# Two fused attention and FFN layers on eight cores: the order of the first stages on four engines, and where the weight scaling runs

## Chip, cores and metric

One Trainium2 chip, all eight NeuronCores of it. Each core runs the same program on its own inputs, and the cores exchange nothing. The metric is the device time in microseconds of the slowest core, as the median of several executions.

## What is computed

The input x has 8 rows of 128 tokens with 128 features, and a context of 8 x 128 tokens with 96 features goes with it. Two layers follow, each an attention step and an FFN step with a residual. Only the first half of layer 0 and the start of its FFN bear on the change:

```python
# layer 0, attention step: cosine similarity of two projections, added to x (128 visual x 128 text tokens)
v = einsum('bsd,hd->bsh', layernorm(x), Wv) + bv        # 64 features
t = einsum('bsd,hd->bsh', ctx, Wt) + bt
x = x + einsum('bih,bjh->bij', v, t) / maximum(|v| * |t|, 1e-8)

# layer 0, FFN step: quantised. Three weights of 128 x 384, each rounded in blocks of 32
s  = maximum(max(abs(w_block)) / 7, 1e-12)
wq = clip(round(w_block / s), -8, 7) * s
# the activations are rounded on a scale that is the maximum over the whole tensor, of all 8 rows

# layer 1: 8-head cross attention over the context, then a mixture of 8 experts, top 2
```

The scale of the activations is global over the 8 rows, so every core computes layer 0 up to the quantised products for all rows, rotated so that its own row is row 0, and the rest for its own row alone.

## The kernel before

The program is written per engine by hand. Each engine has one list of instructions in the order in which the code issues them, and every dependence is a semaphore: `x.wait_ge(s, n)` holds an engine's whole list until the semaphore `s` has reached n. Nothing schedules or reorders.

The names in the first 30 us, on which the change works:

- The loads go out on SyncE's queue in the order x (two halves), `ctxT` (the context, transposed), `wf` (the three FFN weights), `watt`, `small1`, `ctx`, `w1`, `w2`. `small0` (projections and biases of layer 0) goes out on ScalarE's queue.
- VectorE takes the statistics of the 8 rows (L774, L778, L780), in two halves of 4 rows. GpSimd (Pool) makes the reciprocal deviation with a power (`rstd_pow`, L227), and VectorE normalises the 8 rows into `xn` (L783).
- TensorE first runs fill matmuls on a tile of ones, which serve only to keep its clock up (`keep_clock_up`, L307, counts in `WARM`). Then it projects the text tokens (L319, needs `ctxT`), sums the squares of the text projection (`squared_norms(tsq...)`, L331), transposes the 8 normalised rows (`turn_tokens`, L325), projects them (`visual`, L339), sums their squares (L331), spreads the text norms over rows (`text_rows`, L346) and multiplies (`dot_products`, L356). Behind that stand products of the layer-1 weights (L385, L390), the transposes of the rounded FFN weights (`turn_weights`, L397), fill, the transposes of the second layer norm (L419), and the quantised products (L434 to L438).
- ScalarE squares the text projection (`tsq`, L619), copies it with its bias (`tT`, L620), copies the transposed rows (`xnT`, L623), squares the visual projection (`vsq`, L630), and scales the text norms into `cosr` (L642, eight instructions, one for each row).
- VectorE takes the text norms out of PSUM (`take_text_norms`, L812), takes the largest value of each block of all three weights and makes scale and reciprocal of it (L833, L835, L836), takes the visual projection and norms (L824, L818), and rounds the weights to integers (`round_weights`, L829: a write as int16 rounds). Then come the cosines (L848), their addition to the residual `xs` (L854) and the statistics again. All of this is in halves of four rows, `cosines(0)`, `add_cosines(0)`, `cosines(1)`, `add_cosines(1)`.
- Each FFN weight w = 0, 1, 2 takes one path over three engines: division by its scale on Pool (`over_scale`, L245), rounding on VectorE (L829), conversion back to float on ScalarE (`weights_back`, L635), multiplication by its scale on Pool (`back_to_scale`, L262), transposes on TensorE (L397).
- Pool makes the norm powers (`norm_pow`, L233) in its list too, and after the last `back_to_scale` it writes constants that layer 1 needs (L271 to L274) and splits the context into a high and a low part (L279 to L283).

Of the kernel before, what the change touches and what calls it, by code (L numbers as in the profile page):

```python
# [14 lines left out]
def xattn_ffn_two_layers(nc, x, ctxT_in, ctx_in, small0_in, small1_in, wf_in, watt_in, w1_in, w2_in, out):  # L15
# [4 lines left out]
    P, NB, D = x.shape  # L20
    C = ctx_in.shape[2]
# [3 lines left out]
    BLK = 32  # L25
# [21 lines left out]
    with es:  # L47
# [132 lines left out]
        WARM = {"first loads": 20, "token rows": 3, "second layer norm": (8, 2), "token integers": 7, "up scale": 24,  # L180
# [10 lines left out]
        def half(t, h):  # L191
            return t[:, h * HB:(h + 1) * HB, :]

# [19 lines left out]
        def _(pool):  # L213
# [9 lines left out]
            def rstd_pow(k):  # L223

                b = slice(k % 2 * HB, (k % 2 + 1) * HB) if k < 4 else slice(0, 1)
                pool.wait_ge(var_ready, k + 1)
                g.tensor_tensor(out=rstd[:, b], in0=var_eps[:, b], in1=minus_half[:, b], op=ALU.pow).then_inc(rstd_ready, 1)  # L227

            def norm_pow(k):

                i, b = (0, slice(0, NB)) if k == 0 else (1, slice((k - 1) * HB, k * HB))
                pool.wait_ge(nsq_ready, k + 1)
                g.tensor_tensor(out=rn[:, i, b], in0=nsq[:, i, b], in1=minus_half[:, b], op=ALU.pow).then_inc(rn_ready, 1)  # L233

            def per_block(t, w):
                n = FC0 * NBLK
                return t[:, w * n:(w + 1) * n].rearrange("p (n o) -> p n o", o=1).to_broadcast([P, n, BLK])

            def blocks(t, w):
                return t[:, w * FC0:(w + 1) * FC0, :].rearrange("p c (n k) -> p (c n) k", k=BLK)  # L240

            def over_scale(w):

                pool.wait_ge(wscale_ready, 1)
                g.tensor_tensor(out=blocks(wf, w), in0=blocks(wf, w), in1=per_block(wf_rs, w), op=ALU.mult  # L245
                                ).then_inc(wn_ready, 1)

            g.memset(base_e[:, :], E1)
            g.memset(amax[:, 0, 2:3], SCALE_MIN * QMAX).then_inc(guard0, 1)
            g.iota(iota_i[:, :], [[1, NE]], base=0, channel_multiplier=0)  # L250
            rstd_pow(0)
            rstd_pow(1)
            norm_pow(0)
            over_scale(0)
            norm_pow(1)
            norm_pow(2)
            over_scale(1)
            over_scale(2)

            def back_to_scale(w):  # L260
                pool.wait_ge(wi_ready, w + 1)
                g.tensor_tensor(out=blocks(wf, w), in0=blocks(wf, w), in1=per_block(wf_s, w), op=ALU.mult  # L262
                                ).then_inc(wq_ready, 1)
            back_to_scale(0)
            back_to_scale(1)
            rstd_pow(2)
# [3 lines left out]

            g.tensor_copy(ident_r[:, :], ident[:, :])  # L271
            g.memset(max_cols[:, :, :].bitcast(fp32), 0.0)
            g.memset(ctx_hi[:, :, C:CW].bitcast(fp32), 1.0)
            g.memset(ctx_lo[:, :, C:CW].bitcast(fp32), 0.0).then_inc(late_const, 1)  # L274
            pool.wait_ge(ld["ctx"], 16)
            pool.wait_ge(ld["ctxT"], 16)

            pool.wait_ge(xqT_lo_ready, 2)
            g.tensor_copy(ctxT_hi[0:C, :], ctxT[:, :]).then_inc(ctx_step, 1)  # L279
# [21 lines left out]
        def _(pe):  # L301
# [58 lines left out]
            keep_clock_up(7, WARM["token rows"])  # L360
# [3 lines left out]
            turn_tokens(0)  # L364
            turn_tokens(1)
            visual(0)
            visual(1)

            for g in range(2):
                pe.wait_ge(vsq_ready, g + 1)  # L370
                squared_norms(vsq, range(2 * g, 2 * g + 2), 2 + g)
            pe.wait_ge(t_ready, 1)
            pe.wait_ge(nsq_ready, 1)
            for g in range(2):
                text_rows(g)
            for g in range(2):
                dot_products(g)
# [231 lines left out]
        def _(act):  # L609
# [10 lines left out]
            af(tT[:, :], ps[:, 0, :], ACT.Identity, bias=s0("bt", P)).then_inc(t_ready, 1)  # L620
# [16 lines left out]
            weights_back(0)  # L637
            for b in range(NB):
                if b % HB == 0:
                    act.wait_ge(rt_ps, b // HB + 1)  # L640
                    act.wait_ge(rn_ready, 2 + b // HB)
                af(cosr[:, b, :], ps[:, 6 + b // HB, (b % HB) * P:(b % HB + 1) * P], ACT.Copy, scale=rn[:, 1, b:b + 1]  # L642
                   ).then_inc(cosr_ready, 1)
# [116 lines left out]
        def _(dve):  # L760
# [65 lines left out]
            def round_weights(w):  # L826

                dve.wait_ge(wn_ready, w + 1)
                return v.tensor_scalar(wf_i[:, w * FC0:(w + 1) * FC0, :], wf[:, w * FC0:(w + 1) * FC0, :], WMAX, -WMAX - 1.0,  # L829
                                       ALU.min, ALU.max).then_inc(wi_rounded, 1)  # L830
            take_text_norms()
            dve.wait_ge(ld["wf"], 16)
            link(v.tensor_reduce(wf_s[:, :], wf[:, :, :].rearrange("p c (n k) -> p (c n) k", k=BLK), AX.X, ALU.max,  # L833
                                 apply_absolute_value=True))
            link(v.tensor_scalar(wf_s[:, :], wf_s[:, :], 1.0 / WMAX, SCALE_MIN, ALU.mult, ALU.max))  # L835
            v.reciprocal(wf_rs[:, :], wf_s[:, :]).then_inc(wscale_ready, 1)  # L836
            take_visual(0)
            take_norms(0)
            take_visual(1)
            take_norms(1)  # L840

# [17 lines left out]
            round_weights(0)  # L859
            cosines(0)  # L860
            round_weights(1)
# [279 lines left out]
```

## Time and profile before

| | |
|---|---|
| median of 3 executions | 121.85 us (121.82 to 123.06) |
| the profiled execution | 121.5 us |
| its span, slowest core (core 2) | 119.7 us |
| spans of the 8 cores | 117.7 to 119.7 us |
| TensorE matmul busy | 107.7 us, 90% |
| VectorE busy | 82.6 us, 69% |
| ScalarE busy | 62.7 us, 52% |
| Pool busy | 25.2 us, 21% |

The time of an execution holds 1.8 us beside the span of its slowest core. Busy time of TensorE includes the fill matmuls. The profile has a trace of each core; where no core is named below it is core 2.

### The profile page before, as it was taken

To read this page: it belongs to the slowest core of one execution; us is meant where nothing else is said; L and a number is where in the kernel's file an instruction comes from. 1 tells how busy PE (TensorE), PEld (TensorE's weight loads), DVE (VectorE), ACT (ScalarE), POOL (GpSimd) and SP (SyncE) were. 2 spreads that over 40 slices of the span, in tenths; PEclk is the share of its full clock that TensorE was granted. 3 is DMA by queue.
4 is the path that set the end of the run, shared out by engine and by line. 5 is a ranking of instruction groups with operands and counts; after the bars stand their busy time and mean duration, and the time that the engine had idled before them with its cause. 6 is when DMAs were issued, how large, how long until landed. Compare 5 with 4: busy or idle time off the path is not lost.

```text
span 119.7 us, 1922 instructions; the slowest of 8 cores (117.7 to 119.7 us)
## 1 busy us (share of the span) xinstructions
PE 107.7 (90%) x711; PEld 92.0 (77%) x711; DVE 82.6 (69%) x222; ACT 62.7 (52%) x128; POOL 25.2 (21%) x39
## 2 busy tenths in 40 slices
PE   5999899674899999997779999999999988999991
PEld 5987599663678899896657666777778677999991
DVE  5892828899999999899735948975866775352211
ACT  5004675610647899996005249477463720765650
POOL 3060897353069200000034400000000001100000
PEclk9999999999999999999999995999999999999999
DMA  3999899994000000000000000000000000000000
GB/s 96 216 342 284 273 347 328 345 337 159 5 0 5 3 0 0 0 5 0 0 0 0 3 0 0 5 0 0 0 0 0 0 0 0 5 0 0 0 0 22
DMA packets 1560, 8.32 MB, mean 70 GB/s; under 512 B 176, under 2 KB 560, under 8 KB 1168
## 3 DMA queue, kind: packets, MB, share of 16 engines
q1 hardware_dynamic: 1408, 8.15, 22.0%
q8 instruction: 5, 0.08, 0.3%
q10 hardware_dynamic: 144, 0.07, 0.2%
q14 instruction: 3, 0.02, 0.1%
HBM read 8.15 MB, written 0.07 MB: 69 GB/s over the span
## 4 chain that ended last, share of the span: by engine, by line
PE 57%; DVE 21%; ACT 14%; issue 4%; POOL 1%; DVEq 0%; ACTq 0%; POOLq 0%
PE ps L307 7%; PE ps L580 6%; PE ps L588 6%; DVE max_cols L1012 4%; PE ps L519 3%; PE ps L520 3%; PE ps L521 3%; ACT uq_abs L696 3%; PE ps L510 3%; ACT act L676 3%; DVE xn L783 3%; PE ps L511 3%; ACT gq_abs L672 3%; PE ps L512 3%; PE ps L476 3%
## 5 line engine op out<-in xcount | busy, mean ns | idle before, releaser
L307 PE MATMUL ps<-ones 128*128 128x128 f32 x252 | 32.9, 290 | 1.2 <-POOL minus_half L218 1.2
L307 PEld LDWEIGHTS ps<-ones 128*128 128x128 f32 x252 | 31.8, 206 | 2.2 <-POOL minus_half L218 1.2
L227 POOL TENSOR_TENSOR rstd<-var_eps,minus_half 128x4 f32<-128x4 f32 (+1 forms) x6 | 5.2, 873 | 60.3 <-DVE var_eps L780 60.3
L1021 DVE TENSOR_TENSOR P_lo<-E,P_hi 128x512 fp32r<-128x512 f32 x16 | 11.0, 690 | 4.9 <-ACT P_hi L741 4.5
L739 ACT ACTIVATE E<-ps 128x512 f32<-128x512 f32 x16 | 9.7, 604 | 8.7 <-PE ps L512 7.8
L1012 DVE TENSOR_REDUCE max_cols<-ps 128x1 fp32r<-128x1024 f32 x8 | 9.4, 1219 | 3.2 <-PE ps L476 3.1
L756 ACT ACTIVATE hid<-ps,small 128x128 f32<-128x128 f32 x32 | 9.1, 369 | 4.4 <-PE ps L580 4.4
L580 PE MATMUL ps<-x4T,w 128*128 128x128 f32 x64 | 8.7, 279 | 0.4 <-ACT x4T L749 0.4
L1081 DVE SCALAR_TENSOR_TENSOR xs<-ps,gates,xs 128x128 f32<-128x128 f32 x8 | 2.8, 351 | 8.6 <-PE ps L588 8.6
L580 PEld LDWEIGHTS ps<-x4T,w 128*128 128x128 f32 x64 | 7.8, 192 | 0.7 <-ACT x4T L749 0.6
L588 PE MATMUL ps<-w,hid 128*128 128x128 f32 x64 | 8.3, 275 | 0.0
L916 DVE TENSOR_REDUCE amax<-ps 128x1 f32<-128x512 f32 x12 | 8.0, 686 | 0.0
L588 PEld LDWEIGHTS ps<-w,hid 128*128 128x128 f32 x64 | 7.7, 192 | 0.0
L783 DVE TENSOR_SCALAR xn<-xs,mv,rstd 128x128 f32<-128x128 f32 x18 | 5.7, 413 | 1.5 <-POOL rstd L227 1.3
L519 PE MATMUL ps<-P_hi,ctx_hi 128*97 128x512 f32 x16 | 6.6, 413 | 0.0
L520 PE MATMUL ps<-P_hi,ctx_lo 128*97 128x512 f32 x16 | 6.4, 398 | 0.0
L521 PE MATMUL ps<-P_lo,ctx_hi 128*97 128x512 f32 x16 | 6.3, 394 | 0.0
L476 PE MATMUL ps<-ctxT_hi,qT_hi 96*128 96x512 f32 x16 | 5.9, 464 | 0.3
L510 PE MATMUL ps<-qT_hi,ctxT_hi 97*128 97x512 f32 x13 | 5.6, 432 | 0.0
L741 ACT ACTIVATE P_hi<-ps 128x512 fp32r<-128x512 f32 x9 | 5.5, 608 | 0.0
L511 PE MATMUL ps<-qT_lo,ctxT_hi 96*128 96x512 f32 x13 | 5.4, 415 | 0.0
L512 PE MATMUL ps<-qT_hi,ctxT_lo 96*128 96x512 f32 x13 | 5.3, 410 | 0.0
(187 smaller groups left out, 206.2 us busy)
## 6 DMA issues: line engine op xcount, KB each, us to landing
w<-w_dram SPq DMA_DIRECT2D x2, 2048.0 KB, 23.3
watt<-watt_dram SPq DMA_DIRECT2D x1, 1792.0 KB, 13.3
wf<-wf_dram SPq DMA_DIRECT2D x1, 576.0 KB, 7.5
xs<-x_dram SPq DMA_DIRECT2D x2, 256.0 KB, 3.8
ctxT<-ctxT_dram SPq DMA_DIRECT2D x1, 384.0 KB, 5.7
ctx<-ctx_dram SPq DMA_DIRECT2D x1, 384.0 KB, 14.3
small<-small_dram SPq DMA_DIRECT2D x1, 152.0 KB, 13.7
small<-small_dram ACTq DMA_DIRECT2D x1, 65.0 KB, 3.7
```

The source lines that it names most:

```text
L307: mm(ps[:, bank, 0:P], ones[:, :], ones[:, :], start=True, stop=True)
L476: i = mm(ps[:, MAX_BANKS[hd % 2] + k, :], qT_hi[0:C, hd * P:(hd + 1) * P], ctxT_hi[0:C, cols(k)], start=True, stop=True)
L510: mm(o, ctxT_hi[:, k], qT_hi[:, cols(u)], start=True, stop=False)
L519: mm(o, ctx_hi[:, t, :], P_hi[:, t, :], start=(t == 0), stop=False)
L520: mm(o, ctx_lo[:, t, :], P_hi[:, t, :], start=False, stop=False)
L521: mm(o, ctx_hi[:, t, :], P_lo[:, t, :], start=False, stop=(t == NB - 1)).then_inc(pv_ps, 1)
L580: mm(ps[:, HID_BANKS[n % len(HID_BANKS)], 0:P], w1[:, e, c * P:(c + 1) * P], x4T[:, :], start=True, stop=True).then_inc(hid_ps, 1)
L588: i = mm(ps[:, Y_BANKS[e % len(Y_BANKS)], 0:D], hid[:, e, c, :], w2[:, e, c, :], start=(c == 0), stop=(c == FC1 - 1))
L739: i = af(E[:, t, :], o, ACT.Exp, scale=SM_SCALE)
L783: return v.tensor_scalar(xn[:, b, :], xs[:, b, :], mv[:, b, 0:1], rstd[:, b:b + 1], ALU.subtract, ALU.mult)
L1012: v.tensor_reduce(max_cols[:, hd, C:CW], ps[:, MAX_BANKS[hd % 2]:MAX_BANKS[hd % 2] + 2, :], AX.XY, ALU.max, negate=True).then_inc(max_read ...
L1021: v.tensor_tensor(P_lo[:, t, :], E[:, t, :], P_hi[:, t, :].bitcast(fp32), ALU.subtract).then_inc(lo_dve, 1)
```

## The change

It edits the first 25 us of the program, with the later parts left as they are:

1. TensorE: 15 fill matmuls instead of 20 before the text projection, none instead of 3 behind it. The tokens are turned right behind the text projection, ahead of the text norms. The text rows of the second half are spread behind the dot products instead of ahead. The fill around the second layer norm's transposes is 4 and 4 instead of 8 and 2.
2. ScalarE: `tT` is made on VectorE instead. The conversion of weight 0 stands behind the first four `cosr` instructions instead of ahead of all eight.
3. VectorE: makes `tT`; takes the block scales in three thirds, between other steps, instead of in one piece; divides weights 0 and 1 by their scales and rounds both ahead of `cosines(0)`. The rounding of weight 1 used to stand between `cosines(0)` and `add_cosines(0)`.
4. Pool: the late constants and the copy `ctxT_hi` are moved to its start, the copy between the second `rstd_pow` and the first `norm_pow`. Two of the three divisions are gone. `rstd_pow(2)` stands ahead of `back_to_scale(1)` instead of behind it.

```diff
-        WARM = {"first loads": 20, "token rows": 3, "second layer norm": (8, 2), "token integers": 7, "up scale": 24,
+        WARM = {"first loads": 15, "second layer norm": (4, 4), "token integers": 7, "up scale": 24,
...
 Pool
             g.iota(iota_i[:, :], [[1, NE]], base=0, channel_multiplier=0)
+            pool.wait_ge(const_ready, 1)
+            g.tensor_copy(ident_r[:, :], ident[:, :])
+            g.memset(max_cols[:, :, :].bitcast(fp32), 0.0)
+            g.memset(ctx_hi[:, :, C:CW].bitcast(fp32), 1.0)
+            g.memset(ctx_lo[:, :, C:CW].bitcast(fp32), 0.0).then_inc(late_const, 1)
             rstd_pow(0)
             rstd_pow(1)
+            pool.wait_ge(ld["ctxT"], 16)
+            g.tensor_copy(ctxT_hi[0:C, :], ctxT[:, :]).then_inc(ctx_step, 1)
             norm_pow(0)
-            over_scale(0)
             norm_pow(1)
             norm_pow(2)
-            over_scale(1)
-            over_scale(2)
+            pool.wait_ge(wscale_ready, 3)
+            pool.wait_ge(wn_ready, 2)
+            g.tensor_tensor(out=blocks(wf, 2), in0=blocks(wf, 2), in1=per_block(wf_rs, 2), op=ALU.mult).then_inc(wn_ready, 1)
...
             back_to_scale(0)
+            rstd_pow(2)
             back_to_scale(1)
-            rstd_pow(2)
             rstd_pow(3)
             back_to_scale(2)
...
 TensorE
             pe.wait_ge(const_ready, 1)
-            keep_clock_up(7, WARM["token rows"])
+            turn_tokens(0)
+            turn_tokens(1)
             pe.wait_ge(halves_ready, 1)
             pe.wait_ge(tsq_ready, 1)
             squared_norms(tsq, range(HB), 1)
-            turn_tokens(0)
-            turn_tokens(1)
...
+            text_rows(0)
             pe.wait_ge(t_ready, 1)
             pe.wait_ge(nsq_ready, 1)
-            for g in range(2):
-                text_rows(g)
-            for g in range(2):
-                dot_products(g)
+            dot_products(0)
+            dot_products(1)
+            text_rows(1)
...
 ScalarE
-            af(tT[:, :], ps[:, 0, :], ACT.Identity, bias=s0("bt", P)).then_inc(t_ready, 1)
...
-            weights_back(0)
             for b in range(NB):
+                if b == HB:
+                    weights_back(0)
...
 VectorE
+            def weight_scales(w):
+                c = slice(w * FC0 * NBLK, (w + 1) * FC0 * NBLK)
+                link(v.tensor_reduce(wf_s[:, c], blocks(wf, w), AX.X, ALU.max, apply_absolute_value=True))
+                link(v.tensor_scalar(wf_s[:, c], wf_s[:, c], 1.0 / WMAX, SCALE_MIN, ALU.mult, ALU.max))
+                v.reciprocal(wf_rs[:, c], wf_s[:, c]).then_inc(wscale_ready, 1)
+
+            def over_scale(w):
+                dve.wait_ge(wscale_ready, w + 1)
+                v.tensor_tensor(blocks(wf, w), blocks(wf, w), per_block(wf_rs, w), ALU.mult).then_inc(wn_ready, 1)
+
+            dve.wait_ge(tsq_ready, 1)
+            v.tensor_scalar(tT[:, :], ps[:, 0, :], s0("bt", P), None, ALU.add).then_inc(t_ready, 1)
+            dve.wait_ge(ld["wf"], 16)
+            weight_scales(0)
             take_text_norms()
+            weight_scales(1)
             take_visual(0)
             take_norms(0)
+            weight_scales(2)
             take_visual(1)
             take_norms(1)
+            over_scale(0)
+            over_scale(1)
+            round_weights(0)
+            round_weights(1)
...
-            round_weights(0)
             cosines(0)
-            round_weights(1)
             add_cosines(0)
             cosines(1)
             round_weights(2)
```

How the lists of two engines read at these places, before and after. Pool, from the first reciprocal deviations (`rstd`) to the multiplications back (`wf<-wf,wf_s`), before:

```order
L227 TENSOR_TENSOR rstd<-var_eps,minus_half 128x4 [waits var_ready] x2
L233 TENSOR_TENSOR rn<-nsq,minus_half 128x8 [waits nsq_ready]
L245 TENSOR_TENSOR wf<-wf,wf_rs 128x384 [waits wscale_ready]
L233 TENSOR_TENSOR rn<-nsq,minus_half 128x4 [waits nsq_ready] x2
L245 TENSOR_TENSOR wf<-wf,wf_rs 128x384 [waits wscale_ready] x2
L262 TENSOR_TENSOR wf<-wf,wf_s 128x384 [waits wi_ready] x2
L227 TENSOR_TENSOR rstd<-var_eps,minus_half 128x4 [waits var_ready] x2
L262 TENSOR_TENSOR wf<-wf,wf_s 128x384 [waits wi_ready]
```

And in the changed kernel, whose lines have other numbers:

```order
L234 TENSOR_TENSOR rstd<-var_eps,minus_half 128x4 [waits var_ready] x2
L253 CAST ctxT_hi<-ctxT 96x1024 [waits ld_ctxT]
L240 TENSOR_TENSOR rn<-nsq,minus_half 128x8 [waits nsq_ready]
L240 TENSOR_TENSOR rn<-nsq,minus_half 128x4 [waits nsq_ready] x2
L259 TENSOR_TENSOR wf<-wf,wf_rs 128x384 [waits wn_ready,wscale_ready]
L263 TENSOR_TENSOR wf<-wf,wf_s 128x384 [waits wi_ready]
L234 TENSOR_TENSOR rstd<-var_eps,minus_half 128x4 [waits var_ready]
L263 TENSOR_TENSOR wf<-wf,wf_s 128x384 [waits wi_ready]
L234 TENSOR_TENSOR rstd<-var_eps,minus_half 128x4 [waits var_ready]
L263 TENSOR_TENSOR wf<-wf,wf_s 128x384 [waits wi_ready]
```

The copy `ctxT_hi` now stands where VectorE normalises its second four rows, one division is left where three were, and a power stands ahead of the second multiplication back. VectorE, from the norms to the first addition to the residual, before:

```order
L812 TENSOR_SCALAR nsq<-ps 128x8 [waits nsq_ps]
L833 TENSOR_REDUCE wf_s<-wf 128x36 [waits ld_wf]
L835 TENSOR_SCALAR wf_s<-wf_s 128x36 [waits dve_done]
L836 RECIPROCAL wf_rs<-wf_s 128x36 [waits dve_done]
L824 TENSOR_SCALAR vT<-ps,small 128x256 [waits vsq_ready]
L818 TENSOR_SCALAR nsq<-ps 128x4 [waits nsq_ps]
L824 TENSOR_SCALAR vT<-ps,small 128x256 [waits vsq_ready]
L818 TENSOR_SCALAR nsq<-ps 128x4 [waits nsq_ps]
L829 TENSOR_SCALAR wf_i<-wf 128x384 [waits wn_ready]
L848 SCALAR_TENSOR_TENSOR cosr<-cosr,ps 128x512 [waits dots_ps,cosr_ready]
L829 TENSOR_SCALAR wf_i<-wf 128x384 [waits wn_ready]
L854 TENSOR_TENSOR xs<-xs,cosr 128x512 [waits cos_ready]
```

In the changed kernel, the end of the same stretch:

```order
L824 TENSOR_REDUCE wf_s<-wf 128x12
L825 TENSOR_SCALAR wf_s<-wf_s 128x12 [waits dve_done]
L826 RECIPROCAL wf_rs<-wf_s 128x12 [waits dve_done]
L815 TENSOR_SCALAR vT<-ps,small 128x256 [waits vsq_ready]
L809 TENSOR_SCALAR nsq<-ps 128x4 [waits nsq_ps]
L830 TENSOR_TENSOR wf<-wf,wf_rs 128x384 [waits wscale_ready] x2
L820 TENSOR_SCALAR wf_i<-wf 128x384 [waits wn_ready] x2
L839 SCALAR_TENSOR_TENSOR cosr<-cosr,ps 128x512 [waits dots_ps,cosr_ready]
L845 TENSOR_TENSOR xs<-xs,cosr 128x512 [waits cos_ready]
```

Two divisions and two roundings stand ahead of the first cosines, and nothing is left between the cosines and their addition.

## Rows read from the trace of the kernel before

**Rows 1.** The eight cores: span, mean granted TensorE clock.

```profile
core 1: 118.2 us, clock 0.998
core 2: 119.7 us, clock 0.984
core 3: 119.3 us, clock 0.984
```

**Rows 2.** Chain of waits, core 2, to 31 us: start us, us, what.

```profile
1.21 7.35 PE ps L307 x40
...
12.79 0.68 PE ps L339 x4
...
15.22 1.79 PE ps L346 x16
...
18.23 0.69 DVE cosr L848
...
19.59 0.61 DVE xs L854
...
26.88 1.59 DVE xn L783 x4
```

**Rows 3.** Core 2, the load of `ctxT`: issue, and time to landing.

```profile
1.64 0.42 SPq L197 DMA_DIRECT2D ctxT<-ctxT_dram  x1
...
DMA to landing us min/median/max: 5.7/5.7/5.7
```

**Rows 4.** Core 2, timeline of the first layer norm: VectorE and Pool.

```profile
7.03 2.37 DVE L783 TENSOR_SCALAR xn<-xs,mv,rstd 128x128 f32<-128x128 f32 x8
7.20 1.04 POOL L227 TENSOR_TENSOR rstd<-var_eps,minus_half 128x4 f32<-128x4 f32 x1 [0.34 <-DVE var_eps L780]
```

**Rows 5.** Core 2, single instructions of the second layer norm, VectorE and Pool.

```profile
26.79 0.34 DVE L783 TENSOR_SCALAR xn<-xs,mv,rstd 128x128 f32<-128x128 f32 x1
27.05 1.08 DVE L783 TENSOR_SCALAR xn<-xs,mv,rstd 128x128 f32<-128x128 f32 x1
...
27.00 0.28 POOL L271 CAST ident_r<-ident 128x128 fp32r<-128x128 f32 x1
27.23 0.74 POOL L272 MEMSET max_cols<- 128x776 f32 x1
```

**Rows 6.** Core 2, the first two roundings, and Pool's multiplication beside the second.

```profile
15.34 0.35 DVE L829 TENSOR_SCALAR wf_i<-wf 128x384 int16<-128x384 f32 x1
18.84 0.76 DVE L829 TENSOR_SCALAR wf_i<-wf 128x384 int16<-128x384 f32 x1
...
18.55 0.83 POOL L262 TENSOR_TENSOR wf<-wf,wf_s 128x384 f32<-128x384 f32 x1
```

**Rows 7.** Core 2, groups of VectorE by shape, to 31 us: count, busy us, mean ns.

```profile
L854 DVE TENSOR_TENSOR xs<-xs,cosr 128x512 f32<-128x512 f32 x2 | 1.4, 675 | 0.0
L833 DVE TENSOR_REDUCE wf_s<-wf 128x36 f32<-128x1152 f32 x1 | 1.3, 1344 | 0.0
...
L878 DVE TENSOR_SCALAR xnT<-ps,qs 128x512 f32<-128x512 f32 x1 | 0.8, 750 | 0.0
```

**Rows 8.** Pool, the copy `ctxT_hi`, core 2.

```profile
33.78 1.04 POOL L279 CAST ctxT_hi<-ctxT 96x1024 fp32r<-96x1024 f32 x1 [5.73 <-DVE xqT_lo L909]
```

**Rows 9.** The first normalisation (8 rows) on cores 1 and 3, then the second one's last 4 rows there.

```profile
8.02 2.36 DVE L783 TENSOR_SCALAR xn<-xs,mv,rstd 128x128 f32<-128x128 f32 x8
7.77 2.36 DVE L783 TENSOR_SCALAR xn<-xs,mv,rstd 128x128 f32<-128x128 f32 x8
...
26.42 1.66 DVE L783 TENSOR_SCALAR xn<-xs,mv,rstd 128x128 f32<-128x128 f32 x4
26.64 1.43 DVE L783 TENSOR_SCALAR xn<-xs,mv,rstd 128x128 f32<-128x128 f32 x4
```

**Rows 10.** Stretches: us, TensorE busy, granted clock, DMA share, GB/s. Cores 4, then 2.

```profile
28.00:31.50 3.50, 3.18 (x17) 0.54 0.11 47
...
70.00:74.00 4.00, 4.00 (x13) 0.70 0.00 0
```

More of the change, by code:

```diff
@@ L192, in half, with per_block, blocks @@
             return t[:, h * HB:(h + 1) * HB, :]
+        def per_block(t, w):
+            n = FC0 * NBLK
+            return t[:, w * n:(w + 1) * n].rearrange("p (n o) -> p n o", o=1).to_broadcast([P, n, BLK])
+        def blocks(t, w):
+            return t[:, w * FC0:(w + 1) * FC0, :].rearrange("p c (n k) -> p (c n) k", k=BLK)
         @block.sync
@@ L233, in norm_pow @@
                 g.tensor_tensor(out=rn[:, i, b], in0=nsq[:, i, b], in1=minus_half[:, b], op=ALU.pow).then_inc(rn_ready, 1)
[L235 to L246, printed above, removed]
             g.memset(base_e[:, :], E1)
@@ L264, in _ @@
             back_to_scale(0)
+            rstd_pow(2)
             back_to_scale(1)
-            rstd_pow(2)
             rstd_pow(3)
             back_to_scale(2)
[L271 to L274, printed above, removed]
             pool.wait_ge(ld["ctx"], 16)
-            pool.wait_ge(ld["ctxT"], 16)
             pool.wait_ge(xqT_lo_ready, 2)
-            g.tensor_copy(ctxT_hi[0:C, :], ctxT[:, :]).then_inc(ctx_step, 1)
             g.tensor_copy(ctx_hi[:, :, 0:C], ctx[:, :, :]).then_inc(ctx_step, 1)
@@ L830, in round_weights @@
                                        ALU.min, ALU.max).then_inc(wi_rounded, 1)
-            take_text_norms()
[L832 to L836, printed above, removed]
+            def weight_scales(w):
[10 more added lines that the diff above has]
+            weight_scales(0)
+            take_text_norms()
+            weight_scales(1)
             take_visual(0)
             take_norms(0)
+            weight_scales(2)
             take_visual(1)
             take_norms(1)
+            over_scale(0)
+            over_scale(1)
+            round_weights(0)
+            round_weights(1)
             def cosines(g):
```

## Prediction

> **What bounds the kernel now.** I read the cores first [rows 1]. The time is that of core 2, and its 119.7 us are 1.5 us above core 1's 118.2. Part of this is a stretch at the lower clock: between 70 and 74 us core 2 is granted 0.70 of full speed [rows 10]. From the second normalisation's last four rows to the end, core 2 needs 119.7 - 26.8 = 92.9 us and core 1 118.2 - 26.4 = 91.8 [rows 1, 2, 9], so that stretch costs 1.1 us. It lies outside the change, and it can fall on any core.
>
> Then I read the chain of waits [rows 2]. Up to 8.56 us it is fill: 40 records, 20 matmuls. The text projection waits for nothing else on core 2, since `ctxT` landed at 1.64 + 5.7 = 7.34 us [rows 3]. From there the chain runs over TensorE and ScalarE to `cosines(0)` at 18.23, with VectorE idle for 2.5 us ahead of it, and from 18.23 on VectorE alone carries it: cosines, a rounding, addition, statistics, second normalisation. So what counts is how early `cosines(0)` starts, and what VectorE does behind it.
>
> **Fill and text projection.** Five fills fewer at the faster pace of the later ones (the 3 fills behind the projection occupy about 0.9 us with their start, roughly 0.2 each without it; the forty records average 0.18 us) free about 1.1 us. On core 2 the projection then starts at about 7.4 instead of 8.5, when `ctxT` is there. Core 7, where the landing was the later one, gains nothing at this step.
>
> **Tokens ahead of text norms.** The projection ends at about 8.5, and the transposes need `xn`. All eight rows are done at 7.03 + 2.37 = 9.40 us [rows 4]. If that stands, TensorE has turned them at 9.8. But the moved copy `ctxT_hi` is in the way. The single instructions of the second layer norm [rows 5] show what Pool's copies and memsets do to a normalisation: one that starts at 27.05 takes 1.08 us instead of 0.34, and it runs only from 27.79, 0.18 ahead of the end of the memset (27.97). Pool's powers do not do this: there [rows 4] the power runs beside the normalisations and they keep their pace. The second power ends at 7.20 + 1.04 = 8.24, and VectorE's fifth normalisation waits for it. Pool's next instruction is now the copy of 1.04 us [rows 8], with `ctxT` landed. It starts when the power ends, so VectorE is held until 8.24 + 1.04 - 0.18 = 9.10 instead of starting at 8.28. Cost: +0.82 us, from 0 (VectorE gets there first) to 0.9. I take it whole, as [rows 5] have this very instruction losing. The rows are done at 10.22.
>
> The Trainium skill states the same as a lock ("SBUF — State Buffer", section "SBUF: two separate sides"): whichever of Pool and a VectorE instruction in a two-port mode starts first keeps the shared ports for its whole length. By it the 0.82 stands; without it the result would be 0.8 us lower; the trace agrees, with 1.08 us.
>
> TensorE turns the last row at 10.3, does the text norms in 1.0 (ready at 11.5), and starts `visual(0)` at about 11.4 instead of 12.79. Its own path is then 1.3 to 1.4 us earlier.
>
> **VectorE up to the cosines.** From 10.15 on, one list, each item start to start. `tT` out of PSUM 0.68 (0.75 long in a like instruction [rows 7]). Scales of one third 1.0: a reduction of a third of the elements, 1344 ns for 1152 and 0.69 for 512 gives 0.55, then two small instructions with a link each. Text norms 0.1. Second third 1.0. `vT` 0.41, norms 0.08, third third 1.0, `vT` 0.41, norms 0.08. Two divisions at 0.47: the addition takes 675 ns for 512 elements [rows 7], so 384 take about 0.53, 0.06 overlapped. Two roundings at 0.29 (0.35 long [rows 6]). The sum is 6.3 us, so `cosines(0)` could start at 16.4. That is 1.1 us more scale work than in one piece and 1.5 of new work, and it fills the 2.5 us in which VectorE was idle.
>
> A second collision: Pool's one remaining division starts when `norm_pow(2)` is over, 14.88 + 0.2 + 1.0 = 16.1, just when the second rounding is due. [rows 6] have a rounding beside Pool's multiplication of 0.83: 0.76 us instead of 0.35. The bounds are 0 and 0.65. I take 0.6, since the two are due together and Pool needs no later signal. `cosines(0)` starts at 17.0 against 18.23: 1.2 us earlier.
>
> Can the other inputs be there? Power of the text norms 12.1 to 13.7; text rows of the first half, half of 1.79 [rows 2], to 14.7; the dot products, which lie between the rows and 18.23, 1.1 more, to 15.9; four `cosr`, half of 2.2 in eight, from 14.8 to 15.9. All are ready 0.5 us or more before VectorE, so VectorE is the bound in this stage, and behind the copy it is so from the normalisation on.
>
> **Behind the cosines.** The rounding between cosines and addition goes: 19.59 - 18.23 = 1.36 [rows 2] becomes 0.8, 0.55 us. `add_cosines(0)` is 1.8 us earlier than before. The late constants no longer stand beside the second normalisation, whose last four rows took 1.59 [rows 2] instead of about 1.1: another 0.5 (0.3 on cores where it took 1.43 [rows 9]). Together core 2 would gain 2.3 us.
>
> A third collision is less certain. Pool now makes `rstd_pow(2)` ahead of `back_to_scale(1)`, which so starts at about 21.0. At 21.1 `add_cosines(1)` is due (22.9 before, less 1.8). No row shows an addition of two SBUF tensors beside a Pool multiplication; the nearest is that rounding [rows 6]. The bounds are 0 and 0.55; since it hangs on 0.1 us of order, I take half, 0.25. The skill's section counts such an addition among the locked ones when Pool reads SBUF; by it the cost would be 0.55 or, if VectorE is first, 0.
>
> **What costs nothing.** ScalarE's conversion of weight 0 waits behind four `cosr`, with the other four behind it until about 17.9; `cosines(1)` is not due before 20. `turn_weights(1)` waits for the later `back_to_scale(1)` until 21.9, hidden by the second normalisation, which has TensorE waiting until 25 anyway. Pool's constants at 2 to 3.2 us lie in 4 us of idle time. The context split ends 1.0 us earlier relative to the rest, and nothing waits for it.
>
> **The slowest core.** With VectorE as the bound, the start hangs on the loads of x. On cores 1 and 3 `xn` was done 1.0 and 0.7 us later than on core 2 [rows 4, 9], which was hidden so far by fill. Core 2 comes to 119.7 - 2.3 = 117.4. Core 3's last four rows start at 24.99 + 0.73 = 25.7 instead of 26.64, and the 0.3 comes on top: 119.3 - 1.2 = 118.1. Core 1 comes to 26.0 instead of 26.42 and 0.5: 117.2, and 118.3 if the low-clock stretch falls on it. So the slowest is at 118.1 to 118.3, a gain of 1.5, less 0.25 for the third collision: **1.25 us**. From the profiled 121.5 that is 120.25. The profiled run is 0.35 below the median of 121.85, so I forecast **120.6 us**.
>
> **Rivals.** (A) All three collisions are met in full and the list on VectorE is 0.1 longer: 121.0. For it: all are due within 0.1 us. (B) The copy does not hold the normalisations, because VectorE goes first: 0.8 less, 119.8. Against it: [rows 5]. (C) VectorE's work is larger than read: a division there takes Pool's 0.83 instead of 0.5, and the thirds more small instructions' latency. Then the work in front of `cosines(0)` grows by 0.8 to 1.2 and the time is 121.4 to 121.9: the wait for TensorE has turned into a busy VectorE. This is also the case in which the change does not do what it is to do. (D) Slower: the clock. Cores 2 and 3 (70 us) and cores 4 and 7 (28 us, 0.54 [rows 10]) already lose it behind stretches in which TensorE idles. The change takes out 8 fills ahead of the tokens and turns 8 + 2 into 4 + 4, and VectorE makes TensorE wait longer ahead of both. If the low stretch moves onto the quantised products, which run back to back, it costs up to 1.7 us (half of the 3.5 us in [rows 10]), and in the first stage about the 1.1 us that it costs at 70. One gives 121.7 to 122.3, both 123.4. It decides once more than 1.25 us is lost on the slowest core.
>
> **Chances and range.** Forecast 0.38, A 0.22, B 0.15, C 0.15, D 0.10. About 1% (1.2 us) is what a measurement tells from no change. Half of the forecast's case, B and a little of A lie under 120.6: faster 0.45. A third of D is over 123.1: slower 0.06. The range takes in B with some more and D's single loss: 119.5 to 122.2.
>
> **What would show it.** A normalisation of about 1.1 us in the first stage, beside the copy; `visual(0)` at 11.4 and `cosines(0)` at 17.0 after little idle time of VectorE; a long second rounding; the addition 0.7 behind the cosines; the last four normalisations in 1.1; and the slowest core one whose x came late. I am wrong if VectorE still waits for TensorE or ScalarE at the cosines, or if granted clocks between 8 and 36 us fall on more cores than two.

## Result and the profile after

The changed kernel takes **118.18 us** in the median of 5 executions (117.72 to 120.7), the kernel before 123.06 in the same rounds (121.82 to 123.61). The ratio is 0.9725, with a 95% interval of 0.9682 to 0.9769: 2.3 to 3.2% faster. In another session it was 0.9739 [0.9652, 0.9825]. My forecast was 120.6 us with a range of 119.5 to 122.2. So the direction was right, but the gain of 1.0% was much too small, and the measured time lies below the range. Ratios compare fast executions alone, those without a die at a lower clock and within 1.5% of the shortest of their kernel.

The three sessions below ran on three chips, and in every one most executions have cores that lose the clock for some microseconds. So I also use a second measure: the mean span of all cores whose mean granted clock is 0.997 or more ("full-clock cores"), over all executions of a kernel. It is 118.19, 118.24 and 118.21 us for the kernel before in the three sessions (standard error 0.06), which is how well it repeats. For the changed kernel it is 115.30 and 115.24. So on such cores the work became **2.94 us** shorter. This measure leaves out the cores on which a late load took the clock as well, so it tells what the work costs and not how often the clock is lost; the table below has both.

Three cores of the profiled execution (120.7 us), span and mean granted clock:

```profile
core 0: 115.7 us, clock 1.000
core 1: 118.9 us, clock 0.971
core 2: 117.2 us, clock 0.984
```

The slowest one is no model for the others, as its clock shows; I come to it below. I read core 0, at full clock. First its timeline up to `visual(0)` (L332), TensorE, VectorE and Pool: start, busy time, engine, line, operation, then in brackets the wait ahead.

```profile
7.37 1.08 PE L312 MATMUL ps<-ctxT,small 96*64 96x512 f32 x4
7.87 3.05 DVE L774 TENSOR_SCALAR xn<-xs,mv,rstd 128x128 f32<-128x128 f32 x8
8.04 1.04 POOL L234 TENSOR_TENSOR rstd<-var_eps,minus_half 128x4 f32<-128x4 f32 x1 [0.34 <-DVE var_eps L771]
9.03 1.03 POOL L253 CAST ctxT_hi<-ctxT 96x1024 fp32r<-96x1024 f32 x1
9.12 1.03 DVE L774 TENSOR_SCALAR xn<-xs,mv,rstd 128x128 f32<-128x128 f32 x1
10.20 1.10 PE L318 MATMUL ps<-ident,xn 128*128 128x128 f32 x4 [0.84 <-DVE xn L774]
12.13 1.08 PE L332 MATMUL ps<-xnT,small 128*64 128x256 f32 x8
```

The normalisations take 3.05 us instead of 2.37 [rows 4]: the copy holds the one at 9.12, shown here by itself, for 0.68 (1.03 instead of 0.34), and TensorE waits 0.84 for the rows. The power at 8.04 does not hold them. Then VectorE and Pool from the two divisions to the second layer norm:

```profile
15.51 1.02 DVE L830 TENSOR_TENSOR wf<-wf,wf_rs 128x384 f32<-128x384 f32 x2
15.67 1.43 POOL L240 TENSOR_TENSOR rn<-nsq,minus_half 128x4 f32<-128x4 f32 x1 [0.32 <-DVE nsq L809]
16.45 0.62 DVE L820 TENSOR_SCALAR wf_i<-wf 128x384 int16<-128x384 f32 x2
16.89 0.86 POOL L259 TENSOR_TENSOR wf<-wf,wf_rs 128x384 f32<-128x384 f32 x1
16.98 0.68 DVE L854 SCALAR_TENSOR_TENSOR cosr<-cosr,ps 128x512 f32<-128x512 f32 x1
17.70 0.69 DVE L860 TENSOR_TENSOR xs<-xs,cosr 128x512 f32<-128x512 f32 x1
17.71 1.36 POOL L263 TENSOR_TENSOR wf<-wf,wf_s 128x384 f32<-128x384 f32 x1
...
19.74 0.17 DVE L771 TENSOR_SCALAR var_eps<-mv 128x4 f32<-128x4 f32 x1
19.82 0.69 DVE L854 SCALAR_TENSOR_TENSOR cosr<-cosr,ps 128x512 f32<-128x512 f32 x1
...
20.69 0.68 DVE L860 TENSOR_TENSOR xs<-xs,cosr 128x512 f32<-128x512 f32 x1
20.97 1.10 POOL L263 TENSOR_TENSOR wf<-wf,wf_s 128x384 f32<-128x384 f32 x1
...
24.56 1.11 DVE L774 TENSOR_SCALAR xn<-xs,mv,rstd 128x128 f32<-128x128 f32 x4
```

VectorE has no wait here, and none of its rows is longer than alone: two roundings in 0.62, additions of 0.69 and 0.68 [rows 6, 7 for the lengths before]. The margins are small: the second rounding starts at 16.71, 0.18 ahead of Pool's division, and the first addition 0.01 ahead of Pool's multiplication (0.01 to 0.03 on the six cores besides 1 and 2). It is Pool that got longer beside it: the power takes 1.43 instead of 1.01, the multiplications 1.36 and 1.10 instead of 0.83. The cosines follow the start of the first normalisation by 16.98 - 7.87 = 9.11 us. On every core of this execution but cores 1 and 2 this distance is 9.11 to 9.13, whenever x came; before, it was 9.85 to 11.49. That is what "VectorE is the bound from the normalisation on" looks like. It holds where `ctxT` comes early enough: in the second profile of the same kernel (e1) four of the eight cores have 9.12 or 9.13, the others 9.24 to 10.45. From `cosines(0)` to the last four normalisations it is 7.58 or 7.59 us on all eight cores, where it was 26.79 - 18.23 = 8.56 [rows 2, 5].

**Core 1** shows what a late load costs when the clock goes with it. Its timeline, Pool and TensorE, and the clock by stretches of 4 us (us; busy us of TensorE, its weight loads, VectorE, ScalarE, Pool; granted clock; DMA share; GB/s):

```profile
9.57 1.03 POOL L253 CAST ctxT_hi<-ctxT 96x1024 fp32r<-96x1024 f32 x1 [1.40 <-DMA ctxT<-ctxT_dram]
9.65 1.98 PE L312 MATMUL ps<-ctxT,small 96*64 96x512 f32 x4 [2.86 <-DMA ctxT<-ctxT_dram]
11.56 1.97 PE L318 MATMUL ps<-ident,xn 128*128 128x128 f32 x8
...
15.17 1.07 PE L332 MATMUL ps<-xnT,small 128*64 128x256 f32 x6
```

```profile
7.00:11.00 4.00, 1.35 (x4) 0.33 (x4) 2.18 (x9) 0.00 (x0) 2.07 (x2) 0.72 1.06 322
11.00:15.00 4.00, 4.00 (x18) 3.38 (x16) 1.61 (x4) 1.88 (x3) 0.00 (x0) 0.50 0.89 286
```

`ctxT` landed at 9.6 us, TensorE had nothing to do for 2.86 us, and the projection then ran at half the clock (1.2 instead of 2.4 GHz): 1.98 us instead of 1.08. Its cosines start at 20.23. The twenty fills before ended at 8.56 [rows 2] and would have covered part of the wait.

The wait by itself does not take the clock. Core 2 of the same execution waited longer, at full clock, and its projection took 1.08 us:

```profile
9.22 1.08 PE L312 MATMUL ps<-ctxT,small 96*64 96x512 f32 x4 [2.95 <-DMA ctxT<-ctxT_dram]
```

Its cosines start at 17.16, 9.49 behind its first normalisation. `ctxT` landed 0.43 us later on core 1 than on core 2, and the cosines start 3.07 us later; most of the difference is the clock. What decides between the two cores no run here shows: waits of 2.71 (e1, core 5) and 2.88 us (e7, core 4) kept the clock as well, and waits of 1.91 and 2.04 (e4, cores 2 and 6) lost it.

### The profile page after: what moved, and what is told of

It is laid out like the page before. It is cut to its first block, busy times and chain, and to the rows that moved or that the text cites. A ratio compares the mean times of both kernels' runs of the same rounds, so it can differ in the third digit from the quotient of the medians.

```text
span 118.9 us, 1890 instructions; the slowest of 8 cores (114.7 to 118.9 us)
## 1 busy us (share of the span) xinstructions
PE 105.9 (89%) x691; PEld 89.9 (76%) x691; DVE 83.3 (70%) x231; ACT 62.2 (52%) x127; POOL 24.7 (21%) x37
## 4 chain that ended last, share of the span: by engine, by line
PE 49%; DVE 23%; ACT 15%; DMA 7%; issue 3%; POOL 1%; SPq 1%; DVEq 0%; ACTq 0%
DMA ctxT<-ctxT_dram 7%; PE ps L571 6%; PE ps L579 6%; DVE max_cols L1016 4%; PE ps L510 3%; PE ps L512 3%; PE ps L511 3%; ACT uq_abs L687 3%; PE ps L501 3%; ACT act L667 3%; ACT gq_abs L663 3%; PE ps L502 3%; PE ps L503 3%; DVE xn L774 2%; PE ps L324 2%
## 5 line engine op out<-in xcount | busy, mean ns | idle before, releaser
L300 PE MATMUL ps<-ones 128*128 128x128 f32 x232 | 29.8, 287 | 1.2 <-POOL minus_half L225 1.2
L300 PEld LDWEIGHTS ps<-ones 128*128 128x128 f32 x232 | 28.9, 204 | 1.4 <-POOL minus_half L225 1.2
L774 DVE TENSOR_SCALAR xn<-xs,mv,rstd 128x128 f32<-128x128 f32 x18 | 5.1, 340 | 1.5 <-POOL rstd L234 1.3
L610 ACT ACTIVATE tsq<-ps,small 128x512 f32<-128x512 f32 x1 | 0.7, 687 | 9.0 <-PE ps L312 9.0
L467 PE MATMUL ps<-ctxT_hi,qT_hi 96*128 96x512 f32 x16 | 5.1, 410 | 0.3
L425 PE MATMUL ps<-xqT_hi,wfT_hi 128*128 128x512 f32 x12 | 4.9, 405 | 0.5 <-ACT xqT_hi L651 0.5
```

What stands on the lines that cost most here:

```text
L300: mm(ps[:, bank, 0:P], ones[:, :], ones[:, :], start=True, stop=True)
```

## The experiments

Eleven runs in three sessions. "Full" is the mean span of full-clock cores, "lost" how many of the 8 cores per execution had a mean clock under 0.997.

| kernel | median us (n) | ratio to before | full, us | lost |
|---|---|---|---|---|
| before (three sessions) | 121.7, 122.28, 123.39 | | 118.19, 118.24, 118.21 | 2.8, 2.7, 2.5 |
| changed, first | 118.18 (5) | 0.9725 [0.9682, 0.9769] | 115.30 | 1.2 |
| e1 changed, again | 118.53 (6) | 0.9739 [0.9652, 0.9825] | 115.24 | 1.5 |
| e2 copy behind the rows | 119.58 (7) | 0.983 [0.9739, 0.9921] | 114.90 | 1.6 |
| e3 first fill 20 | 119.38 (6) | 0.9782 [0.9692, 0.9873] | 115.31 | 2.3 |
| e4 scaling as before | 120.42 (12) | 0.9917 [0.9873, 0.9962] | 116.89 | 5.2 |
| e5 constants late | 119.78 (5) | 0.9833 [0.9771, 0.9895] | 115.79 | 2.2 |
| e6 text norms first | 120.58 (5) | none formed | 115.97 | 1.4 |
| e7 fill 8 and 2 | 119.44 (5) | 0.9879 [0.9821, 0.9938] | 115.39 | 3.2 |
| e8 before + scaling alone | 121.84 (11) | 1.0001 [0.9935, 1.0066] | 117.27 | 3.6 |
| e9 before + less fill alone | 126.28 (5) | none formed | 117.67 | 5.6 |
| e10 as e2, again | 119.65 (6) | 0.9857 [0.9779, 0.9934] | 114.85 | 2.2 |
| e11 power behind | 120.26 (4) | none formed | 115.59 | 3.2 |

The standard error of a mean span is 0.05 to 0.12 us. "None formed" stands where the record has no ratio.

**e1, the changed kernel again**, the measure for the rest of its session.

> The changed kernel once more, as the measure for the three beside it. If its gain lies in the first 25 us, the granted clock of most cores stays at 1.00 and the ratio to the kernel before comes out near 0.97 again. If the large gain of the first measurement was luck with the clock, it comes out nearer to 0.98 to 0.99, which is what the places in the list of VectorE account for.

Measured: as in the first session, 115.24 us at full clock, ratio 0.9739.

**e2 and e10, the copy behind the rows.** One wait more on Pool:

```diff
             pool.wait_ge(ld["ctxT"], 16)
+            pool.wait_ge(xn_ready, NB)
             g.tensor_copy(ctxT_hi[0:C, :], ctxT[:, :]).then_inc(ctx_step, 1)
```

> The changed kernel with Pool's copy ctxT_hi held until all 8 rows are normalised. Theory of the shared ports: the 8 normalisations take 2.36 us instead of 3.05, and everything behind them is up to 0.7 us earlier on each core on which the copy fell among them: 0.5 to 0.7 us faster than the changed kernel. Rival: the start hangs on the landing of ctxT on the slowest core, and the time does not change (less than 0.2 us).

> The changed kernel with the copy ctxT_hi behind the eighth normalisation, once more and in more rounds. If its 0.37 us on cores at full clock is real, their mean span is again 114.9 us against about 115.3 of the changed kernel; the median lies between 117.5 and 119.5, by how often cores lose the clock. If it was chance, the span is 115.2 or more.

Measured: 114.90 and 114.85, so 0.4 us come back, not 0.68. The rows of e10's core 0 show both halves of this:

```profile
7.74 2.37 DVE L775 TENSOR_SCALAR xn<-xs,mv,rstd 128x128 f32<-128x128 f32 x8
10.02 0.74 DVE L834 TENSOR_SCALAR tT<-ps,small 128x512 f32<-128x512 f32 x1
10.24 1.03 POOL L254 CAST ctxT_hi<-ctxT 96x1024 fp32r<-96x1024 f32 x1 [1.29 <-DVE xn L775]
...
16.18 0.67 DVE L855 SCALAR_TENSOR_TENSOR cosr<-cosr,ps 128x512 f32<-128x512 f32 x1
```

The rows take 2.37 again, and the cosines start 8.44 us after them instead of 9.11. This core gets nearly all of it. On others VectorE, now early, waits for ScalarE's `tsq` (which waits for `ctxT`) or the norms, and the distance is up to 10.1 (core 4 of e10). The executions as a whole did not get shorter (medians 119.6 against 118.2 and 118.5): 1.6 and 2.2 cores lost the clock instead of 1.2 and 1.5, which is too little data to call a difference.

**e3, 20 fills instead of 15; e7, 8 and 2 instead of 4 and 4** around the second layer norm:

```diff
-        WARM = {"first loads": 15, "second layer norm": (4, 4),
+        WARM = {"first loads": 20, "second layer norm": (4, 4),
```

> The changed kernel with 20 fill matmuls ahead of the text projection, as before. If fill was the bound there, the projection starts up to 1.1 us later on cores where ctxT is early; since VectorE's rows are done only at 10 to 11 us, about 0.3 to 0.7 of it should reach the end. Rival: the five fills bridge the wait for ctxT and keep the clock, and the kernel is equal or faster, with fewer disturbed clocks than with 15 fills (the profile of the changed kernel has a core that idles 2.86 us and falls to half clock).

> The changed kernel with the fill around the second layer norm at 8 and 2 again. TensorE waits for VectorE there, so the span of a core at full clock should not change by over 0.1 us. What may change is how many cores lose the clock later: with the change 17 of 100 core spans had a stretch at the lower clock, before it 35. If the fill does that, this kernel goes back toward 35; if not, the share stays and comes from where the stages now fall in time.

Measured: 115.31 and 115.39, so fill costs 0.04 and 0.12 us in the changed kernel: with the tokens ahead, the rows of x come later than the fill ends. More fill did not keep the clock up either: 2.3 and 3.2 cores lost it, against 1.4 in 11 executions of the changed kernel.

**e9, the same fill edit in the kernel before**, alone:

```diff
-        WARM = {"first loads": 20, "token rows": 3, "second layer norm": (8, 2),
+        WARM = {"first loads": 15, "token rows": 0, "second layer norm": (8, 2),
```

> The kernel before with two numbers of the change alone: 15 fill matmuls instead of 20 ahead of the text projection and none instead of 3 behind it. If fill set the start of the stage in the kernel before, as the chain of waits there says, spans of cores at full clock fall by 0.5 to 1.0 us. If the loads of x and ctxT set it already, as the run with 20 fills in the changed kernel suggests for the new order, they fall by less than 0.3 us.

Measured: 0.54 us less at full clock, from 12 spans of full-clock cores, and longer executions, with 5.6 of 8 cores that lose the clock: even its two shortest, 121.73 and 122.54 us, are above the three shortest of the kernel before beside them (120.63 to 121.45). Its TensorE on core 5, then the stretches of that core (columns as above):

```profile
9.20 1.08 PE L319 MATMUL ps<-ctxT,small 96*64 96x512 f32 x4 [2.51 <-DMA ctxT<-ctxT_dram]
11.22 1.36 PE L331 MATMUL ps<-halves,tsq 128*128 128x128 f32 x8 [0.94 <-ACT tsq L619]
12.37 1.91 PE L325 MATMUL ps<-ident,xn 128*128 128x128 f32 x8
```

```profile
8.00:12.00 4.00, 1.86 (x11) 1.04 (x12) 3.07 (x16) 1.27 (x2) 1.78 (x2) 1.00 1.04 346
12.00:16.00 4.00, 3.94 (x21) 2.66 (x19) 2.09 (x5) 1.76 (x4) 2.47 (x2) 0.58 0.98 296
```

TensorE waited 2.51 us for `ctxT` and 0.94 for `tsq`, and ran at half the clock afterwards. Cores 0, 1, 4 and 7 of the same execution lost it far behind the edit, at 56, 70, 28 and 70 us. Core 1:

```profile
70.00:74.00 4.00, 3.94 (x11) 2.54 (x11) 2.50 (x4) 3.75 (x8) 0.00 (x0) 0.66 0.00 0
```

So the fill was a bound before and is none after. In the old order the half microsecond came with more lost clocks. That the removed fill caused them is shown for no core: four of the five in this profile lose it elsewhere, and the count rests on 5 executions.

**e4, the scaling as before**: all three divisions on Pool between the powers, the second rounding behind `cosines(0)`; everything else is as in the changed kernel.

```diff
 Pool
             norm_pow(0)
+            over_scale(0)
             norm_pow(1)
             norm_pow(2)
+            over_scale(1)
+            over_scale(2)
...
 VectorE
-            over_scale(0)
-            over_scale(1)
             round_weights(0)
-            round_weights(1)
             cosines(0)
+            round_weights(1)
             add_cosines(0)
```

> The changed kernel with all three divisions on Pool again, the second rounding between cosines and addition again, the thirds of the scales and all else kept. My forecast gave the removed rounding 0.55 us behind the cosines and took the work ahead of them as filling idle time. So about 0.6 us slower than the changed kernel, plus 0.4 if the rounding beside Pool's multiplication is slow again, less what the cosines gain by 1.5 us less work on VectorE ahead of them: 0.3 if TensorE is ready then. Expected: 0.3 to 1.0 us slower. Rival: no difference, since the cosines then start that much earlier.

Measured: 116.89, 1.62 us more, the largest part of the change. On all eight cores 8.89 or 8.90 us lie between `cosines(0)` and the last four normalisations instead of 7.58, 1.31 of it; ahead of the cosines the shortest distance is 9.44 instead of 9.11, 0.33 of it. Core 1's timeline shows three prices of a division on Pool:

```profile
13.73 0.83 POOL L256 TENSOR_TENSOR wf<-wf,wf_rs 128x384 f32<-128x384 f32 x1
14.52 1.98 POOL L240 TENSOR_TENSOR rn<-nsq,minus_half 128x4 f32<-128x4 f32 x2
15.65 1.15 ACT L638 ACTIVATE cosr<-ps,rn 128x128 f32<-128x128 f32 x4 [2.53 <-POOL rn L240]
16.83 0.69 DVE L852 SCALAR_TENSOR_TENSOR cosr<-cosr,ps 128x512 f32<-128x512 f32 x1 [1.31 <-ACT cosr L638]
17.44 0.88 DVE L825 TENSOR_SCALAR wf_i<-wf 128x384 int16<-128x384 f32 x1
18.05 0.95 POOL L268 TENSOR_TENSOR wf<-wf,wf_s 128x384 f32<-128x384 f32 x1
18.23 1.31 DVE L858 TENSOR_TENSOR xs<-xs,cosr 128x512 f32<-128x512 f32 x1
```

The norm powers queue behind the division, so ScalarE waits 2.53 and VectorE 1.31 us. The rounding behind the cosines is held to 0.88 by Pool's divisions (1.62 us for two, from 16.47). And the addition, 0.68 alone, is held to 1.31 by a multiplication that started 0.18 us ahead of it. This is the case of my third collision, which no row had shown. The Trainium skill says the same of it ("SBUF — State Buffer", section "SBUF: two separate sides"): a VectorE instruction with two SBUF inputs and a GpSimd one that reads SBUF shut each other out for the whole instruction, whichever starts first. The trace agrees, with 1.31 us here, and with 1.36 on Pool's side where VectorE was first.

**e8, the scaling part alone in the kernel before** (the edits of VectorE's and Pool's list that e4 undoes, the scales in thirds, and `weights_back(0)` behind four `cosr`; the tokens, `tT`, constants, copy, second power and fills stay as in the kernel before).

> The kernel before with the scaling alone: the thirds, two divisions and two roundings on VectorE ahead of the cosines, the third division on Pool, ScalarE's conversion behind four cosr. All of TensorE's order, fill, the constants and the copy as before. Putting the scaling back in the changed kernel cost 1.6 us on cores at full clock. If that is the worth of the part by itself, this one is 1.6 us faster than before (118.2 to about 116.6 us span). If it needs the earlier start of the visual branch, VectorE's list now starts with the text norms at 11.7 us and ends 1 us later than there, and the gain is 0 to 0.8 us.

Measured: 0.97 us less at full clock, but a ratio of 1.0001. Here the cosines still wait 0.5 us for TensorE, and 3.6 cores per execution lose the clock.

**e5, constants late** (the five lines on Pool behind `back_to_scale(2)` again) and **e6, text norms first** (tokens and text norms on TensorE in their old order, with the 3 fills; the text rows stay as changed). The diff is e6's:

```diff
-            turn_tokens(0)
-            turn_tokens(1)
+            keep_clock_up(7, 3)
...
             squared_norms(tsq, range(HB), 1)
+            turn_tokens(0)
+            turn_tokens(1)
```

> The changed kernel with Pool's four late constants back behind the last multiplication, beside the second normalisation. My forecast: the last four normalisations take 1.6 us again instead of 1.1 and the kernel is 0.5 us slower on every core. Rival: the stall is taken up by the wait for TensorE behind it and nothing is seen at the end.

> The changed kernel with the text norms ahead of the tokens again on TensorE, with 3 fills ahead of them. The first measurements put the bound on VectorE from the normalisation on. If that holds only because the tokens come first, visual(0) is then about 1 us later and VectorE waits for it at vT: 0.3 to 1.0 us slower. If VectorE has enough of its own work to do (text norms come earlier, thirds of the scales fill), 0 to 0.2 us.

Measured: 115.79 and 115.97, so 0.52 and 0.70 us more. In e5 the last four normalisations take longer beside Pool's constants, 1.42 or 1.43 us on all eight cores of the profile instead of 1.11. Core 4:

```profile
25.08 1.42 DVE L774 TENSOR_SCALAR xn<-xs,mv,rstd 128x128 f32<-128x128 f32 x4
25.29 0.29 POOL L266 CAST ident_r<-ident 128x128 fp32r<-128x128 f32 x1
25.52 0.84 POOL L267 MEMSET max_cols<- 128x776 f32 x1
```

The rows thus show 0.31 of the 0.52 us. In the kernel before five of eight cores took 1.66 there and three 1.43, which would make up most of the rest if e5's other executions have both lengths; they were not profiled.

In e6 the distance from the first normalisation to the cosines is 8.81 and 8.84 us on the cores whose x came late (2 and 1), and 10.01 to 11.08 on the four whose x came earliest: there VectorE waits for the visual branch again (0.77 us for `vsq` on core 0). Its core 2 also lost a collision that the changed kernel wins, an addition behind a multiplication that was 0.11 us ahead:

```profile
17.27 0.83 POOL L263 TENSOR_TENSOR wf<-wf,wf_s 128x384 f32<-128x384 f32 x1
17.38 1.27 DVE L861 TENSOR_TENSOR xs<-xs,cosr 128x512 f32<-128x512 f32 x1
```

**e11, the power behind again** (Pool):

```diff
             back_to_scale(0)
-            rstd_pow(2)
             back_to_scale(1)
+            rstd_pow(2)
```

> The changed kernel with rstd_pow(2) behind back_to_scale(1) again, as before. My prediction charged 0.25 us to the power standing ahead, for an addition that the later multiplication would hold. If Pool is the one that waits whenever the two meet, as the trace of the changed kernel shows, the span stays within 0.15 us of the changed kernel's; if the addition lost its 0.25 us there, it falls to about 115.0.

Measured: 115.59, outside both expectations and on the other side of mine: the power ahead is worth 0.3 us. Core 0's timeline says why:

```profile
18.67 0.83 POOL L263 TENSOR_TENSOR wf<-wf,wf_s 128x384 f32<-128x384 f32 x1 [0.37 <-ACT wf L625]
18.96 0.56 DVE L771 TENSOR_SCALAR var_eps<-mv 128x4 f32<-128x4 f32 x1
19.44 0.68 DVE L854 SCALAR_TENSOR_TENSOR cosr<-cosr,ps 128x512 f32<-128x512 f32 x1
```

Pool's list stands at the multiplication early, and it starts while VectorE is between small instructions. It then holds `var_eps`, 0.17 us of work, for 0.56, and `cosines(1)` start 0.48 us behind the start of `var_eps` instead of 0.08. On the other cores it is 0.33 to 0.47, and the way from `cosines(0)` to the last four normalisations is 7.80 to 7.95 us instead of 7.58. In the changed kernel the power, which needs `var_eps`, keeps the multiplication back until VectorE is busy with `add_cosines(1)`, and there Pool waits.

## Why the prediction was right or wrong

**Right: the bound.** VectorE from the normalisation on, as the constant distance of 9.11 us shows, but for one wait of 0.28 us for TensorE at 14.11 and for the cores whose `ctxT` is late. `visual(0)` was foreseen at 11.4 with a first normalisation at 7.03, 4.4 us behind it, and came 4.3 behind it on core 0. e3 confirms that fill stopped counting, and e9 that it counted before: 0.54 us, where I read up to 1.1 on a core whose `ctxT` is early.

**Right: the copy.** 0.68 us instead of 0.82 on core 0, where the power and the copy stand to the normalisations as I had them. The held row lasts from 9.12 to 10.15 and needs 0.34, so VectorE went on at about 9.8, some 0.25 ahead of the copy's end (10.06), where I took 0.18. As a net price on all cores it is 0.4 (e2, e10). Rival B is out, and so is C: two divisions on VectorE took 1.02 us, where I had 1.0.

**Right: the constants.** 0.5 forecast, 0.52 measured (e5), of which the rows of the profile show 0.31.

**Wrong: the second collision.** "`cosines(0)` at 17.0", with 0.6 us for a rounding held by Pool's division. Both roundings took 0.62 together. Pool's division came 9.02 us behind the first normalisation, where I had 9.07, but VectorE had its second rounding under way at 8.84, where the forecast's list puts it at about 9.1. Pool was not ahead, since its power at 15.67, which I took at its length alone, 1.0, lasted 1.43 beside VectorE's divisions. So the race was won by 0.18 us; no run moves Pool's power by itself. I forecast 9.97 us from the first normalisation to the cosines; it is 9.11. 0.6 of the difference is this collision, 0.13 the copy, and the rest the list being a little shorter.

**Wrong: the third collision**, not in its mechanism (e4: 0.68 becomes 1.31) but in who loses. I took half of 0.55 on VectorE. Pool lost it: 1.10 instead of 0.83, and 1.36 at the first addition. VectorE won that first addition on every core of the eight profiles that have it in this place (the changed kernel, e1 to e3, e5, e7, e10, e11); core 2 of e6 lost it. My prediction did not price this race at all, so that it was won is luck as far as the forecast goes. And e11 shows that the edit which I charged for it, the power ahead, gains 0.3 us. Rival A, which had all collisions in full, lay on the wrong side.

**Not foreseen: a gap.** Before, 0.33 us without a named releaser lay between `var_eps` and `cosines(1)` on every core I read; it is there in e9, and gone in the changed kernel, in e4 and in e8. Here is core 2 of the kernel before:

```profile
21.55 0.17 DVE L780 TENSOR_SCALAR var_eps<-mv 128x4 f32<-128x4 f32 x1
21.80 1.01 POOL L227 TENSOR_TENSOR rstd<-var_eps,minus_half 128x4 f32<-128x4 f32 x1 [0.73 <-DVE var_eps L780]
22.04 0.69 DVE L848 SCALAR_TENSOR_TENSOR cosr<-cosr,ps 128x512 f32<-128x512 f32 x1 [0.33 <-issue]
```

What it is stays open: no run tests it. With it gone, 7.58 us instead of my 8.0 lie between `cosines(0)` and the last four rows.

**Wrong: the sum.** The failed step is the price of the collisions. What the runs took back in front of the cosines (0.6 and 0.13, and about 0.13 of the list), behind them (0.4, of which the gap is 0.33), and the 0.25 make 1.5 us. The two collisions priced too high are 0.85 of that, the copy 0.13: I priced races as lost, or half lost, by the engine on the path, and it won two of three. Core by core the correction fits. I had gains of 2.05 us for core 2, 0.95 for core 3 and 0.75 for core 1 (2.3, 1.2 and 1.0 less the 0.25), which become 3.6, 2.5 and 2.3. The rows give the same: distances to the cosines of 11.20, 10.31 and 9.85 against 9.11, then 0.98, and 0.55 or 0.32 for the last rows. Over the eight cores before, and the six after whose distance is 9.11 to 9.13, the rows give 1.63 + 0.98 + 0.46 = 3.1 us, near the 2.94 of the full-clock cores.

The undone parts, 1.62 + 0.70 + 0.52 + 0.32 + 0.12 + 0.04, come to 3.3 us, less the 0.4 that the copy costs: 2.9. The parts touch each other, so this fits better than it has to.

**Partly right: rival D.** It gave a first stage that loses the clock, and core 1 of the profiled execution is that case, with 15 fills and `ctxT` at 9.6. But it was not what the change does on average: 1.4 cores per execution lose the clock in the changed kernel, 2.7 before. The median gained more than the work did (3.2 to 4.9 us in two sessions against 2.94), and fewer losses are the likely rest. That the whole change has so few, while its fill part alone has 5.6, its scaling part alone 3.6 and the change without the scaling 5.2, is measured but not explained. Of 41 losses in the thirteen profiles 31 lie between 54 and 62 or 66 and 78 us, in code that no edit touches.

## What to carry to other kernels

Where Pool and VectorE hold each other, an edit's worth hangs on who starts first. A dense list does not secure it: VectorE's queued rounding and addition won in the changed kernel and lost in e4, where Pool's own list was dense too, and between small instructions VectorE lost in e11. So compare the start times of both lists, lengthen the other engine's rows as well, since that moves its next collision, and price a race with a margin of 0.1 or 0.2 us as open. Work of the off-path engine put behind a signal that falls just ahead of a dense stretch of the other gained 0.3 us here (e11). And measure fill and order together: the same removal gained 0.54 us in one order, 0.04 in the other, and came with more lost clocks where nothing else was moved up.

## What the hardware did that I had not expected

- Pool's power on 4 columns lasted 1.43 us beside VectorE's divisions of two SBUF inputs, instead of 1.01, yet it never held a normalisation: `xn` keeps 0.30 us a row beside it.
- An instruction of 0.17 us was held to 0.56 by Pool's multiplication (e11, core 0; 0.41 to 0.55 on the others), so even tiny ones on the path pay.
- TensorE's clock fell to half after waits of 2.5 and 2.9 us in the first stage, and stayed there while TensorE was busy without a gap: 4.00 us of 4.00 busy at 0.50 on core 1, 3.94 of 4.00 at a mean of 0.58 in e9. After a wait of 2.95 us on core 2 it did not fall.
